# A two-layer graph attention kernel on Trainium2: each batch's source scores turned in 32x32 blocks by VectorE before they are stored to DRAM

### What is the reference?

```python
xl = (x @ W1).reshape(B, N, 4, 128)
asrc = einsum('bnhf,hf->bnh', xl, att_src1)      # sources' scores
adst = einsum('bnhf,hf->bnh', xl, att_dst1)      # targets' scores
e = leaky_relu(asrc[:, :, None, :] + adst[:, None, :, :], 0.2)
e = where((adj > 0) | eye, e, NEG_INF)
attn = softmax(e, axis=1)                        # over the sources
h = elu(einsum('bsdh,bshf->bdhf', attn, xl) + b1)
# second layer: the same with one head; x = layernorm(x + out)
# third layer:  softmax over axis 1 of leaky(s_i + s_j), leaky(attention @ Wh)
# x = layernorm(x + third layer)
```

### Which lines change?

A new VectorE instruction, one for each batch from the third on, reads the 32 score columns of `val1` (four blocks of nodes, two groups, four scores) of all 128 partitions and transposes each 32x32 square of them into `scores_t`. In `scores_t` a partition holds 32 neighbouring nodes of one head's scores, so that a row of DRAM is written in 16 pieces of 32 numbers (128 bytes), where the kernel before writes 512 pieces of 4 bytes. SyncE's store waits for this instruction and no longer for ScalarE's copy. VectorE issues it in the unit `pos == 2`, ahead of `keep_edges`, after a wait for the last block of `val1` (and for the store three batches earlier to be done with the tile).

```diff
--- before.py
+++ after.py
@@ -146,6 +146,7 @@
         x1n = [sb(f"x1n{i}", [P, NB, D]) for i in range(2)]
         x1_t = sb("x1_t", [P, KD, N])
         a_rows = sb("a_rows", [P, H, N])
+        scores_t = sb("scores_t", [P, NB * G * 4])
         act3 = sb("act3", [P, NB, D])
         res2 = sb("res2", [P, NB, D])
 
@@ -201,6 +202,7 @@
         x_loaded = [sem(f"x_loaded{i}") for i in range(4)]
         out_stored = sem("out_stored")
         a_stored = sem("a_stored")
+        scores_turned = sem("scores_turned")
         a_spread = [sem(f"a_spread{i}") for i in range(H)]
 
 
@@ -334,13 +336,13 @@
 
             def store_scores(n):
 
-                sp.wait_ge(val1_ready, (n + 1) * NB)
+                sp.wait_ge(scores_turned, n - 1)
                 for h in range(H):
                     if n > 2:
                         sp.wait_ge(a_spread[h], 16 * (n - 2))
-                    with nc.allow_non_contiguous_dma(reason="columns of scores"):
-                        sp.dma_start(a_dram[h].rearrange("(b p) -> p b", p=P), val1[n % 2][:, :, h // 2, HC + h % 2])\
-                            .then_inc(a_stored, 16)
+                    first = h // 2 * 4 + h % 2
+                    sp.dma_start(a_dram[h].rearrange("(b q i) -> q b i", b=NB, i=32),
+                                 scores_t[first:P:NB * G, :]).then_inc(a_stored, 16)
 
             def spread_scores(n):
 
@@ -1071,6 +1073,13 @@
                 nc.vector.tensor_tensor(x_lo[:].rearrange("p k n -> p (k n)"), bG[:],
                                         x_hi[:].rearrange("p k n -> p (k n)"), ALU.subtract).then_inc(x_lo_ready, 1)
 
+            def turn_scores(n):
+
+                dve.wait_ge(val1_ready, (n + 1) * NB)
+                if n > 2:
+                    dve.wait_ge(a_stored, 16 * H * (n - 2))
+                nc.vector.transpose(scores_t[:], val1[n % 2][:, :, :, HC:HX]).then_inc(scores_turned, 1)
+
             def invert_3(m):
                 dve.wait_ge(exp3_done, (m + 1) * NB)
                 if m:
@@ -1271,6 +1280,8 @@
                     make_mask(n + 1)
                 if g == LAST - 1:
                     invert(final_head)
+                if pos == 2 and n + 1 < B:
+                    turn_scores(n + 1)
                 if pos == 4 and 0 <= n - 3 < B:
                     norm_stats(n - 3, 1, res2, res2_done, 2, stats2, moments2)
                 if this and this.row:
```

### What does the profiler show before the change?

One profiled execution on the slowest core, in us unless ns is written; L12 is line 12 of the kernel. 1 busy time (PEld: TensorE's weight loads), 2 busy tenths in 40 slices (PEclk: granted clock), 3 DMA queues, 4 the chain that ended last, 5 costly groups with the idle time before them and its releaser, 6 DMA issues.

```text
span 881.7 us, 17000 instructions
## 1 busy us (share of the span) xinstructions
PE 839.4 (95%) x5996; PEld 788.6 (89%) x5996; DVE 745.3 (85%) x1922; ACT 692.9 (79%) x1302; POOL 277.0 (31%) x244
## 2 busy tenths in 40 slices
PE   6798989999999999999999999999999999999896
PEld 4688879999999999999999999899999999889675
DVE  6868797979798888979888896988889798897766
ACT  2677869788796978879697887969788796979563
POOL 0002020233343333334333333433333343334222
PEclk9899999999999999999999999999999999999999
DMA  9123131322313131231423123042312301200002
GB/s 250 55 73 73 48 96 50 96 49 55 93 47 97 68 101 50 70 96 32 93 70 99 49 57 111 26 98 72 96 49 56 106 33 25 72 1 2 24 1 72
DMA packets 100379, 59.81 MB, mean 68 GB/s; under 512 B 66244, under 2 KB 84804, under 8 KB 100296
## 3 DMA queue, kind: packets, MB, share of 16 engines
q1 hardware_dynamic: 100296, 58.73, 24.6%
HBM read 41.82 MB, written 8.50 MB: 57 GB/s over the span
## 4 chain that ended last, share of the span: by engine, by line
PE 75%; DVE 11%; ACT 8%; issue 3%; another core or an unknown queue 0%; POOL 0%; DMA 0%; SPq 0%; POOLq 0%; DVEq 0%; ACTq 0%
PE bUU L558 19%; PE bUU L580 11%; PE bUU L569 10%; PE bG L652 10%; PE bG L670 9%; PE bG L640 4%; PE bB L518 3%; DVE junk L1010 3%; PE bUU L548 2%; ACT att L787 2%; DVE att L1010 2%; PE bG L667 2%; DVE att L1057 1%; PE bA L518 1%; ACT att L802 1%
## 5 line engine op out<-in xcount | busy, mean ns | idle before, releaser
L558 PE MATMUL bUU<-val,att 128*128 128x129 f32 x2048 | 249.5, 275 | 1.3 <-DVE att L1061 1.3
L558 PEld LDWEIGHTS bUU<-val,att 128*128 128x128 f32 x2048 | 240.2, 192 | 2.9 <-issue 1.9
L1061 DVE SCALAR_TENSOR_TENSOR att<-mask_n,att 128x2048 f32<-128x2048 bf16 x64 | 148.5, 2320 | 74.8 <-ACT att L802 69.8
L787 ACT ACTIVATE att<-bB,val 128x512 f32<-128x512 f32 x320 | 204.1, 716 | 5.2 <-PE bB L518 5.2
L802 ACT ACTIVATE att<-att 128x2048 f32<-128x2048 f32 x64 | 123.7, 1933 | 0.6
L426 POOL TENSOR_SCALAR var_eps<-moments 128x4 f32<-128x4 f32 x29 | 29.9, 1032 | 299.1 <-DVE moments L1103 299.1
L1010 DVE CUSTOM_DVE_ANT_0 junk<-mask_t,a_rows,val 128x512 bf16<-128x512 bf16 x168 | 121.8, 778 | 0.0
L569 PE MATMUL bUU<-val,att 128*128 128x257 f32 x480 | 113.1, 385 | 5.1 <-DVE att L1057 4.0
L580 PE MATMUL bUU<-val3s,att 128*128 128x256 f32 x480 | 108.3, 379 | 0.2 <-DVE res L1091 0.2
L1010 DVE CUSTOM_DVE_ANT_0 junk<-mask_t,bA,val 128x512 bf16<-128x512 bf16 x152 | 104.1, 740 | 4.2 <-PE bA L518 4.2
L569 PEld LDWEIGHTS bUU<-val,att 128*128 128x128 f32 x480 | 87.7, 190 | 21.9 <-DVE att L1057 5.4
(11 more groups left out here) (128 smaller groups left out, 1690.5 us busy)
## 6 DMA issues: line engine op xcount, KB each, us to landing
adj_in<-in_adj_dram SPq DMA_DIRECT2D x16, 1024.0 KB, 5.8
a_rows<-a_rows_dram SPq DMA_DIRECT2D x56, 256.0 KB, 3.8
x_in<-in_x_dram SPq DMA_DIRECT2D x16, 512.0 KB, 6.7
out_dram<-act SPq DMA_DIRECT2D x14, 512.0 KB, 2.9
mask_t<-mask_n SPq DMA_TRANSPOSE x64, 2.5
a_rows_dram<-val SPq DMA_DIRECT2D x56, 2.0 KB
att<-in_L_gnn_W_dram SPq DMA_DIRECT2D x4, 128.0 KB, 3.3
val<-in_L_gnn_W_dram SPq DMA_DIRECT2D x1, 512.0 KB, 7.4
```

Of the source, the lines that this page charges most:

```text
L558: ins = nc.tensor.matmul(to[:, (d % 2) * FX:(d % 2 + 1) * FX], p[:, s, d * P:(d + 1) * P], val1[u.batch % 2][:, s, u.index // 2, values], ...
L787: nc.scalar.activation(p[:, b], bB[:], ACT.Prelu, bias=a_col(u, b), alpha=SLOPE)\
L1061: nc.vector.scalar_tensor_tensor(flat(p), mask_n[u.batch % 3][:, 0:NB * N], BIG, flat(p), ALU.add, ALU.min)\
```

### How long did it take before?

| what | value |
| --- | --- |
| median of 3 runs | 887.39 us (885.66 to 888.89) |
| the profiled execution | 883.62 us, its span 881.7 us |
| TensorE matmul (PE) busy | 839.4 us, 95% |
| VectorE (DVE) busy | 745.3 us, 85% |
| ScalarE (ACT) busy | 692.9 us, 79% |
| GpSimd (POOL) busy | 277.0 us, 31% |
| mean granted TensorE clock | 0.992 |
| DMA packets | 100379, of them 66244 under 512 B |

### Did it help?

Run time stayed within half a per cent, down by 0.38%.

The changed kernel takes 883.21 us (median of 11 runs, 880.43 to 884.56), the kernel before 885.66 us in 11 runs beside it (883.31 to 888.89). Over all these runs the ratio is 0.9962, 95% interval 0.9945 to 0.9979: faster by 3.4 us, with an interval of 1.9 to 4.9. (The medians are 2.5 us apart, the means, 882.72 and 886.09, 3.4.) The three runs shown ahead of the prediction had a median of 887.39, 1.7 us above that of the 11.

What follows compares the result with a forecast made beforehand. It took TensorE and the short exchanges around it as the bound (waits 75% PE, 0% DMA). 0 us removed and 0 us added gave 887.4 us, less perhaps a few tenths: 887.3 us, range 884.6 to 890.0.

Steps and rivals of the forecast that it cites:

- The slow store goes away: SyncE's 14 waits of about 10 us for 4-byte pieces shrink; rows stand 7 us earlier, worth 0 on the path.
- a few tenths for fewer packets: Possible gain across the kernel from fewer DMA packets: perhaps a few tenths of a us off 887.4 us.
- The wait for the store falls from 10 us to 2 to 3: SyncE's wait before reading the rows back, in each of 14 batches: from about 10 us to 2 to 3 us.
- The new instruction takes 0.2 to 0.3 us and fits in VectorE's gap: One VectorE instruction per batch, 3 to 4 us in all, inside a 2.55 us idle gap: 0 us added.
- The way to the slower side: VectorE late in many batches puts 3.5 us on the path, rows' read slows VectorE: 891 us; chance of slower 0.11.

### Why was the prediction wrong?

The prediction was no change, 887.3 us, 884.6 to 890.0. The kernel took 883.21 us, 0.38% (0.21 to 0.55%) less than before. Part of the distance is the starting value: 887.39 us was the median of three runs, and 11 runs gave 885.66. With that start the same range would have run from about 882.9 to 888.3 and taken in 883.21. That would have been luck: the price of the store would have been missing all the same.

**The main cause.** A store to DRAM in 2048 pieces of 4 bytes sends its packets out in about 3 us and then takes 8 to 9 us more to land. While it lands, TensorE's signals to the other engines come up to 2 us after the recorded ends of their matmuls in some batches, and ScalarE, which does not use the store's data, stands still for them. Writing the same scores in 64 pieces of 128 bytes takes this away. In the trace of the kernel before, four turns of a batch take 52.07, 51.94, 51.52 and 51.34 us where the undisturbed ones take 51.05: 2.67 us in sum. After the change there is no such turn, and no signal of TensorE is over 0.02 us late. With the 4-byte store alone put back, and VectorE's turning kept, the ratio to the kernel before was 1.0007 (0.9989 to 1.0024) and turns of 52.1 to 52.2 us were back. With 4-byte pieces added to the changed kernel that nobody waited for, the time rose to 897.27 us, against 885.74 for the kernel before beside it; with as many pieces of 128 bytes it was 882.8 us, and with as many pieces of 4 bytes into SBUF 883.95 us, against 883.74 beside these two.

Point by point:

- *The slow store goes away, but that is worth 0 on the path, as the chain has 0% DMA and VectorE's searches that read the rows never waited.* This step failed. It is true of those who wait for the data: with the read held back until 13.6 us after the store, the kernel took 882.89 us and kept its gain. But it asked only what is gained by data that come sooner, and not what the transfer does to others while it is under way; in the sum that stood only as a few tenths for fewer packets, with no row behind them, and it measured 3.4 us. The price was in the trace, in a row of the waits that names neither DMA nor a line that reads the rows, and in the chain under "another core or an unknown queue", where two stretches, 1.92 and 1.78 us of 881.7, round to 0%.

The waits of ScalarE and VectorE with no releaser on record, in the kernel before (total, times, longest):

```profile
DVE att L1061 <- issue: 4.9, 2, 3.0
ACT val L855 <- remote: 3.7, 2, 1.9
```

ScalarE's two are such stalls, in the turns of 52.07 and 51.94 us. VectorE's two are not: both ended within 0.11 us of ScalarE's exponentials. One of them, 1.95 us, is the usual wait in a turn of 51.05 us; the other was 1 us longer as ScalarE had been held up by a signal of TensorE that came 1.01 us late.

- *"Perhaps a few tenths for fewer packets".* The sign was right, the reason and the size were not. 2048 more packets of 128 bytes for each batch left a time of 882.8 us and caused no stall. Measured were 3.4 us (1.9 to 4.9), and one trace shows 2.67 us as four long turns. The sign is surer than the size: beside the changed kernel with its read held back (882.89 us), the kernel before took 885.74 us; the runs with a mean granted clock of 0.991 or more had medians of 881.38 and 882.54 us, those below it 883.87 and 886.29, so 1.2 and 2.4 us apart.
- *The wait for the store falls from 10 us to 2 to 3.* It fell to 1.1 us on average.
- *The new instruction takes 0.2 to 0.3 us and fits in VectorE's gap ahead of the exponentials.* Held: 213 ns each, 14 of them, 3.0 us in all. VectorE waited 7.8 us for ScalarE's copy ahead of 12 of them, and its idle time before `keep_edges` fell from 69.8 to 57.9 us. The kernel with the turning and the old store takes the time of the kernel before, within an interval that leaves room for a cost of 2.1 us. The times do not show that it costs nothing: the runs of that kernel with a mean granted clock of 0.991 or more took 884.75 us (median of 10), against 882.54 (10) for the kernel before. The trace does not show a cost either: nothing waits there for the new instruction but the store, and from the fifth on its turns without a late signal take 50.99 to 51.08 us.
- *The way to the slower side, a late VectorE and rows read in a busier stretch.* Neither came about: the rows' read now starts 3.3 us after the store, and the turns stay at 51.05 us.

The Trainium skill, "DMA: Bandwidth & Descriptors", section Specifications, says that below 512 bytes a transfer is done as a read-modify-write. The 4-byte pieces agree with a costly write side: they were out in 3 us and landed only 8 to 9 us later. But pieces of 128 bytes, under that bound as well, landed in 2.0 us in stores of 64 KB and caused no stall, so the harm seen here lies below 128 bytes; of smaller sizes only 4 bytes was run.

**What stays open.** How the landing of the pieces delays TensorE's signals, and whether TensorE's own work stood still with them, as the ends of matmuls in the trace are modelled. The engines' instructions come by DMA, and in the kernel before a packet of them took 6.5 us in the disturbed turn, where none took over 0.55 us on that queue after the change. The Trainium skill, "Runtime: NRT & Kernel Launch", section Instruction fetch mechanics, describes such fetches of 16 KB on a DMA queue of each sequencer's own. The 49 packets with 0.80 MB on queue 8 agree in size, the 34 with 0.28 MB on queue 14 are half as large. Yet with the added pieces that nobody waited for, ScalarE stood still for 2.98 us in a stretch of 12 us with no packet of instructions on record. So late instructions are not the whole of it; ScalarE waited there for transposes of TensorE whose rows end 2.09 us before it could start. Which batches are hit isn't shown either: the same store is made in all 14, late signals came behind six, and four turns were long.

### What carries over to other kernels?

A scatter of 4-byte pieces to DRAM has a price that no wait for it shows: look for idle time with no releaser (here "remote" on ScalarE) between its issue and its landing, ask which engine's signal was waited for and when its row ends, and compare the length of equal turns of the loop. If the pieces can be made 128 bytes long by one 0.2 us instruction in an idle gap, do it even where nobody waits for the data. And when a forecast is "no change", take the starting value from more than three runs: three were 1.7 us off here, half the effect. For the same reason compare only runs made side by side: the kernel before took 885.7 us in two series and 883.7 us in the third.

### What did the runs show of the hardware?

- 2048 pieces of 4 bytes to DRAM go out in 3 us and land about 12 us after their issue; for 8 to 9 us of that the data queue shows no packet. SyncE waits 10 us for them on average, and 1.1 us for 64 pieces of 128 bytes.
- While they land, TensorE's signals can come late: up to 2.05 us in the kernel before, up to 5.42 us with twice the pieces. In the four traces without 4-byte writes to DRAM none came over 0.02 us after the recorded end of its instruction.
- Transfers queued behind them suffer: packets of 2 KB took 1.8 us each in that time, and SyncE needed 9.14 us to issue four reads, against 1.8.
- The harm isn't linear, and it depends on what follows: the pieces of one batch's scores cost the kernel 3.4 us, twice as many 20 us (902.41 against 882.89 without any, side by side), and once as many with the reads issued right behind them 14 us (897.27).
- 2048 pieces of 128 bytes to DRAM, or of 4 bytes to SBUF, for each batch caused no stall and no late signal.
- A transpose of 128x32 numbers of 4 bytes in squares of 32x32 takes VectorE 213 ns.
